# A second sort run slot by slot beside the layer-0 experts

**Profile.** How to read it: one execution, slowest core, us unless ns; L and a number is a source line. 1 busy time by engine, 2 the same in 40 slices (tenths; PEclk the granted TensorE clock), 3 DMA queues, 4 the chain that set the end, 5 groups by cost and what they waited for, 6 DMA issues and landing times. The chain is left out here.

```text
span 3059.8 us, 45569 instructions
## 1 busy us (share of the span) xinstructions
PE 2156.8 (70%) x14802; PEld 1671.4 (55%) x14802; DVE 1706.2 (56%) x3852; ACT 1348.1 (44%) x3180; POOL 1664.8 (54%) x1594
## 2 busy tenths in 40 slices
PE   4486392564599996486411588777775399999998
PEld 4362152453466664363211476666654267999996
DVE  7889545898311224889766666666675830111113
ACT  4368334774212221268604327767664031343433
POOL 0246564566477777877731573777773226344441
PEclk9999696777599997599855798888887589999999
DMA  3140033300422223144212344666662123356335
GB/s 92 60 127 1 18 66 73 57 1 1 85 56 50 38 44 93 39 134 91 49 53 60 69 138 155 197 216 216 215 215 93 49 85 91 123 195 223 123 122 131
DMA packets 184621, 301.62 MB, mean 99 GB/s; under 512 B 90827, under 2 KB 143678, under 8 KB 174121
## 3 DMA queue, kind: packets, MB, share of 16 engines
q1 hardware_dynamic: 105308, 168.04, 18.5%
q0 software_dynamic: 79168, 131.91, 16.1%
HBM read 266.22 MB, written 105.72 MB: 122 GB/s over the span
## 5 line engine op out<-in xcount | busy, mean ns | idle before, releaser
L1892 POOL DMA_INDIRECT ge_near<-gat_src,s_other x512 | 529.5, 1034 | 164.3 <-issue 159.1
L3292 POOL DMA_INDIRECT he_buf<-wh_dram,s_other x400 | 390.2, 976 | 164.5 <-issue 120.0
L982 POOL DMA_INDIRECT pl_table<-s_key,s_other x272 | 305.6, 1124 | 255.6 <-DMA pl_table<-s_key,s_other 177.2
L2787 ACT ACTIVATE x_hT<-bank,x_w 128x128 f32<-128x128 f32 x448 | 164.4, 367 | 262.6 <-PE bank L2729 231.4
L3412 ACT ACTIVATE he_buf<-he_buf,he_e 128x128 f32<-128x128 f32 x800 | 236.4, 387 | 2.5
L2729 PEld LDWEIGHTS bank<-x_xT,x_w 128*128 128x128 f32 x1792 | 208.7, 192 | 2.8
L2729 PE MATMUL bank<-x_xT,x_w 128*128 128x128 f32 x1792 | 208.9, 275 | 0.0
L2739 PE MATMUL bank<-x_w,x_hT 128*128 128x256 f32 x896 | 202.5, 379 | 0.0
L3524 DVE SCALAR_TENSOR_TENSOR he_buf<-he_buf,he_cont 128x256 f32<-128x256 f32 x375 | 182.8, 488 | 28.8 <-issue 0.4
L2274 DVE TENSOR_TENSOR XN<-bank,arena 125x256 f32<-125x256 f32 x100 | 42.5, 425 | 279.5 <-PE bank L2237 279.5
L2225 PE MATMUL bank<-XT,arena 128*128 128x500 f32 (+1 forms) x448 | 180.4, 556 | 14.9 <-ACTq L2255 8.1
(11 more groups left out here) (750 smaller groups left out, 5675.2 us busy)
## 6 DMA issues: line engine op xcount, KB each, us to landing
he_result<-he_buf SPq DMA_DIRECT2D x25, 2080.0 KB, 7.8
XN<-s_a_dram SPq DMA_DIRECT2D x57, 512.0 KB
x_y<-XN SPq DMA_DIRECT2D x24, 448.0 KB
ge_near<-gat_src,s_other POOLq DMA_INDIRECT x512
x_x<-zero SPq DMA_DIRECT2D x1, 7196.0 KB, 42.6
x_xs<-x_x SPq DMA_DIRECT2D x56, 128.5 KB, 2.1
he_buf<-wh_dram,s_other POOLq DMA_INDIRECT x400, 2.8
arena<-x_y SPq DMA_DIRECT2D x2, 2800.0 KB
```

The source lines that it names most:

```text
L982: pool.indirect_dma_start(out=self.table, out_offset=bass.IndirectOffsetOnAxis(ap=self.goal[:, c:c + 1], axis=0), in_=self.val[:, c:c + 1] ...
L1892: pool.indirect_dma_start(out=G[:, c, 0:HF + H], out_offset=None, in_=m.gat_src, in_offset=bass.IndirectOffsetOnAxis(ap=ed.other[:, c:c + ...
L2787: act.activation(self.hT[u % 2][:, f, :], m.ps[f % 4][:, 0:TS], ACT.Gelu, bias=self.rb1[u % self.B][:, f:f + 1]).then_inc(self.racted, 1)
L3292: pool.indirect_dma_start(out=buf[j][:, c, 0:HF + H], out_offset=None, in_=m.wh_dram, in_offset=bass.IndirectOffsetOnAxis(ap=ed.other[:, t ...
```

**Old kernel.**

| what | before |
|---|---|
| median of three runs | 3062.56 us (3061.65 to 3066.47) |
| the profiled execution, time and span | 3061.53 us, span 3059.8 us |
| mean granted TensorE clock | 0.852 of full speed |
| busy: TensorE, VectorE, ScalarE, GpSimd | 2156.8, 1706.2, 1348.1, 1664.8 us |
| experts' VectorE adds (line 2274) | 100, mean 425 ns, first at 846.75 us |
| gathers `ge_near<-gat_src` | 512, busy 529.5 us, first at 847.8 us, last at 1541.6 us |

**Computes.**

```python
h = (x_flat @ W_gat).reshape(M, HEADS, NUM_EXPERTS)          # layer 0: attention over edges, for the gates
e = leaky_relu(a_src[src] + a_dst[dst], negative_slope=0.2)
e_max = segment_max(e, dst); ee = exp(e - e_max[dst])
denom = segment_sum(ee, dst); agg = segment_sum(h[src] * (ee / denom[dst]), dst)
...
for ei in range(4):                                           # layer 0: four dense experts, FF width 512
    hh = gelu(x @ W1[ei] + b1[ei])
    out = out + g[..., None] * (hh @ W2[ei] + b2[ei])
...
m = segment_max(e, src); ex = exp(e - m[src])                 # layer 1: sums over edges by src
denom = segment_sum(ex, src); agg = segment_sum(alpha[:, :, None] * Wh[dst], src)
```

**Modification.** The second sort becomes a class of its own, `SortBeside`, and runs in numbered slots. Every tile's second product of an expert and every half of a chunk's first product is followed by one slot of the sort on TensorE, VectorE and ScalarE; slots left after the experts run by themselves. The counting sort no longer keeps the table of counts of all 401 columns and no longer scans it: it counts each block's total, keeps the running base of a block, and in the rank phase builds the one-hots of a block a second time, multiplies them into that block's counts and scans those alone. The experts' chunks have two tiles instead of four (first products of 250 columns, not 500), their weights take a ring of two, and their results leave through a small buffer instead of `XN`. The four parts of the logits' sums go from 128, 80, 176 and 128 columns to 128, 128, 144 and 112; parts 0 and 1 are placed at slots 86 and 150. The semaphores behind which GpSimd gathers now follow the experts' events alone. The diff, cut:

```diff
+class SortBeside(Sort):
+    FIRST = 6
+    USES = 5
...
+        self.rank_at = self.FIRST + self.nb + 7
+        self.move_at = self.rank_at + self.USES * self.nb + 5
+        self.slots = self.move_at + 2 * (self.nm + 2)
...
+    def block_of(self, n):
+        return divmod(n - self.rank_at, self.USES)
+    def bank(self, t, use):
+        return self.ring[(t * self.USES + use) % 3]
...
+    def vector_a(self, dve, t):
+        return dve.tensor_tensor(self.wide(self.oa[t % 2]), self.pairs(self.a2[:, at(t, BC), :], BC, 128),
+                                 self.row(BC, 128), ALU.is_equal)
+    def vector_b(self, dve, t):
+        return dve.tensor_tensor(self.wide(self.ob[t % 2][:, :, :]), self.pairs(self.b2[:, at(t, BC), :], BC, KB),
+                                 self.row(BC, KB), ALU.is_equal)
+    def vector_count(self, dve, t):
+        if t >= 2:
+            dve.wait_ge(self.used1, t - 1)
+        self.vector_a(dve, t)
+        self.vector_b(dve, t).then_inc(self.hot1, 1)
+    def vector_again(self, dve, t):
+        if t < 2:
+            dve.wait_ge(self.used1, self.nb)
+        self.vector_a(dve, t)
+        self.vector_b(dve, t).then_inc(self.hot2, 1)
...
+    def vector_base(self, dve, t):
+        now, high, rest = self.now[:, :], self.high[t % 2][:, :], self.rest[t % 2][:, :]
+        if t:
+            dve.tensor_tensor(now, now, self.tots[:, (t - 1) * KB:t * KB], ALU.add)
+            dve.drain()
+        dve.tensor_copy(high, now)
+        dve.drain()
+        dve.tensor_tensor(rest, now, high, ALU.subtract)
+        dve.drain().then_inc(self.based, 1)
+    def vector_within(self, dve, t):
+        dve.wait_ge(self.counted, t + 1)
+        dve.tensor_tensor_scan(self.within[t % 2], self.go_on, self.bank(t, 0)[:, :], 0.0, ALU.mult, ALU.add)
+        dve.drain().then_inc(self.scanned, 1)
...
+    def vector_slot(self, dve, n):
+        nb = self.nb
+        a = n - self.FIRST
+        if 0 <= a < nb - 2:
+            self.vector_count(dve, a + 2)
+        elif a == nb:
+            self.vector_again(dve, 0)
+            self.vector_turned(dve, 0)
+        elif a == nb + 1:
+            self.vector_totals(dve)
+            self.vector_again(dve, 1)
+        elif a == nb + 3:
+            self.vector_starts(dve)
+            self.vector_turned(dve, 1)
+        elif n == self.rank_at - 1:
+            self.vector_within(dve, 0)
+        elif n >= self.rank_at:
+            t, use = self.block_of(n)
+            if t < nb:
+                if use == 2 and t + 1 < nb:
+                    self.vector_within(dve, t + 1)
+                elif use == 3:
+                    self.vector_choose(dve, t)
+                    if t + 2 < nb:
+                        self.vector_base(dve, t + 2)
+                elif use == 4 and t + 2 < nb:
+                    self.vector_again(dve, t + 2)
+                elif use == 0 and 1 <= t < nb - 1:
+                    self.vector_turned(dve, t + 1)
+            elif n == self.rank_at + self.USES * nb:
+                twice = lambda x: x.unsqueeze(2).broadcast_to((128, self.cols, 2))
+                dve.tensor_scalar(self.val2, twice(self.ed.other[:, :]), float(N - 1), -self.MID, ALU.min, ALU.add)
+                self.vector_places(dve)
+                for t in range(2):
+                    self.vector_move(dve, t, t)
+            elif n > self.move_at:
+                t, h = divmod(n - self.move_at, 2)
+                if h == 1:
+                    if t + 2 < self.nm:
+                        self.vector_move(dve, t + 2, t + 2)
+                    elif t + 2 < self.nm + 2:
+                        self.vector_move_start(dve, t + 2 - self.nm)
+    def tensor_slot(self, pe, n):
+        m, nb = self.m, self.nb
+        a = n - self.FIRST
+        if 0 <= a < nb:
+            self.tensor_count(pe, a)
+        elif a == nb + 2:
+            pe.wait_ge(self.tot_kept, 1)
+            pe.wait_ge(self.row_ready, 1)
+            pe.matmul(m.ps[6][:, 0:1], m.low[:, :], self.rsum[:, :], start=True, stop=True).then_inc(self.row_sum, 1)
+        elif n == self.rank_at - 3:
+            self.tensor_again(pe, 0)
+        elif n == self.rank_at - 2:
+            self.tensor_same(pe, 0, 0)
+        elif n == self.rank_at - 1:
+            self.tensor_same(pe, 0, 1)
+        elif n >= self.rank_at:
+            t, use = self.block_of(n)
+            if t < nb:
+                if use < 2:
+                    self.tensor_same(pe, t, use + 2)
+                elif t + 1 < nb:
+                    if use == 2:
+                        self.tensor_again(pe, t + 1)
+                    else:
+                        self.tensor_same(pe, t + 1, use - 3)
+                if use < 4:
+                    self.tensor_rank(pe, t, use)
+            elif n >= self.move_at:
+                self.tensor_half(pe, *divmod(n - self.move_at, 2))
...
+    def tensor_again(self, pe, t):
+        out = self.bank(t, 0)[:, :].rearrange("p (b c) -> p c b", c=BC)
+        self.bank_free(pe, t, 0)
+        pe.wait_ge(self.hot2, t + 1)
+        pe.wait_ge(self.based, t + 1)
+        pe.matmul(out[:, 0, :], self.m.ident16[:, :], self.rest[t % 2][:, :], start=True, stop=True)
+        for c in range(BC - 1):
+            last = pe.matmul(out[:, c + 1, :], self.oa[t % 2][:, c, :], self.ob[t % 2][:, c, :],
+                             start=True, stop=True)
+        last.then_inc(self.counted, 1)
...
+    def scalar_slot(self, act, n):
+        nb = self.nb
+        if n == self.FIRST + nb:
+            act.wait_ge(self.used1, nb)
+            act.copy(self.tots[:, 0:512], self.ring[0][:, :])
+            act.copy(self.tots[:, 512:nb * KB], self.ring[1][:, 0:nb * KB - 512]).then_inc(self.tot_kept, 1)
+        elif n == self.rank_at - 2:
+            self.scalar_mask(act, 0, 0)
+        elif n == self.rank_at - 1:
+            self.scalar_mask(act, 0, 1)
+        elif n >= self.rank_at:
+            t, use = self.block_of(n)
+            if t < nb:
+                if use < 2:
+                    self.scalar_mask(act, t, use + 2)
+                elif use > 2 and t + 1 < nb:
+                    self.scalar_mask(act, t + 1, use - 3)
+            elif n == self.rank_at + self.USES * nb:
+                act.wait_ge(self.negated, 1)
+                for h in range(2):
+                    self.scalar_half(act, 0, h)
+            elif n >= self.move_at:
+                t, h = divmod(n - self.move_at, 2)
+                if t + 1 < self.nm + 2:
+                    self.scalar_half(act, t + 1, h)
...
-            small = Arena(m.XT, K2 * N)
-            s1 = Sort(m, next_edges, *next_lists, small.take, arena.all[:, 0:(COLS1 + 1) * KB])
-            PARTS = ((0, 128), (128, 208), (208, 384), (384, 512))
-            dec = m.sb("ge_dec", [128, 192, H])
+            s1 = SortBeside(m, next_edges, *next_lists, arena.take)
+            PARTS = ((0, 128), (128, 256), (256, 400), (400, 512))
+            dec = m.sb("ge_dec", [128, 144, H])
+            SPREAD_AT, PART_AT = 64, (86, 150)
...
+                    n = 0
+                    for q in range(ex.CHUNKS):
+                        ex.store(sp, q)
+                        if q % ex.PER == ex.PER - 1 and q // ex.PER < 2:
+                            ex.load(sp, (q // ex.PER + 2,))
+                        for n in range(n, n + ex.CT + ex.tiles_of(q)):
+                            if n == s1.rank_at:
+                                s1.starts(sp)
+                            if s1.keys_due(n) is not None:
+                                s1.keys(sp, s1.keys_due(n))
+                        n += 1
+                        if q == 28:
+                            keep(0)
+                        elif q == 44:
+                            keep(1)
...
-                        if 6 <= c < 280:
-                            ex.behind(pool, 1.25 * c - 6.8)
-                        elif 328 <= c < 354:
-                            pool.wait_ge(s1.kept1, 2 + math.floor((c - 324) * 0.856))
-                        elif 382 <= c < 456:
-                            pool.wait_ge(s1.masked, 4 + math.floor((c - 380) * 1.33))
-                        elif 466 <= c < 512:
-                            pool.wait_ge(s1.used4, 4 + math.floor((c - 463) * 0.61))
+                        if c >= 10:
+                            ex.behind(pool, math.floor(c * 2 * ex.CT * ex.CHUNKS / (nb * BC) - 4))
...
-                    ex.vector(dve, 0)
-                    ex.vector(dve, 1)
-                    s.spread(dve)
-                    dve.drain()
-                    ex.vector(dve, 2, beside(0))
-                    ex.vector(dve, 3, beside(1))
-                    dve.wait_ge(ex.freed, 4 * (NCH + 1))
-                    s1.vector(dve)
+                    s1.vector_begin(dve)
+                    n = 0
+                    for q in range(ex.CHUNKS):
+                        for j in range(ex.CT):
+                            if j < ex.tiles_of(q):
```

(270 more changed lines are left out.)

190 lines of the change are left out of this document (added).

**Outcome.** Slower: a run takes 0.72% more time than it did.

The kernel with the change takes 3081.61 us (median of 10 runs, 3074.84 to 3087.78); beside it, the kernel before takes 3060.13 us (10 runs, 3050.78 to 3066.47). The ratio is 1.0072, with a 95% interval of 1.0059 to 1.0086: slower by some 21.5 us, or 0.7%.

The account below looks back on a forecast made before the run. GpSimd's 512 gathers were taken to bound the kernel here; some 11 us from dropped scans cancels against second one-hots and block scans, and the tail gains 5 us, giving 3058 us, range 3040 to 3082.

Parts of the forecast that it names:

- That the gathers bind, and not the sort: Where the change acts, GpSimd's 512 gathers, from 847.8 to 1541.6 us, hold the kernel, not the experts or the sort.
- The sort was expected to end near 1500 us: Sort spread over the experts' matmuls: with stalls between slots it ends near 1500 us, where it was, off the path.
- The tail: Logits' last two parts after the last gathers: 34.2 us should become some 29 us with 144 and 112 columns, gaining 5.
- That the gathers end near 1543 us again: All 512 gathers stay; dropped scans and added sort work about cancel, so the gathers end near 1543 us as before.
- the long scans: Scans over the table of counts, gathers' pitch 1.67 us beside them; dropping them gives back some 11 us.
- the second building of the one-hots: In the new sort: building one-hots twice and scanning block by block takes about as much as the some 11 us given back.
- the pitch beside count, ranks and moves: Time per gather: 1.25 us beside the experts, 1.31 beside ranks, 1.46 beside moves.
- The named way to the slower side: Slots average over 3.2 us, not some 2.8; sort ends near 1560 us, tail some 25 us later, 3082 us; slower 0.29.

**Why the prediction was wrong.**

**The main cause.** The change is slower because GpSimd's 512 gathers, which set the end of this stage, meet more and worse stalls by VectorE. A gather that starts while VectorE runs an operation with both inputs in SBUF stands until that operation is over. The sum of these delays rose from 46.2 to 70.4 us, and the last gather moved from 1541.6 to 1564.9 us. Shown by a pair of runs: with the number row that VectorE compares with to build the one-hots of the count and the moves held in PSUM, the builds became almost twice as long (2.28 us instead of 1.23), the count's delays fell from 18.0 to 0.0 us, and the kernel fell from 3081.61 to 3060.86 us (21.5 and 3.6 us above the kernel before, each beside its own runs of it); with the same float32 row in SBUF, and builds just as long, the count's delays were 37.2 us and the kernel took 3131.18 us. The Trainium skill, "SBUF — State Buffer", section "Who interferes with whom", states that a VectorE instruction with two SBUF inputs contends with a GpSimd instruction that reads SBUF; the pair of runs agrees, with 0.0 and 37.2 us. The same section reports of an earlier probe that `tensor_tensor` did not stall a DMA; here it holds up the indirect gathers, and the measurement decides.

**That the gathers bind, and not the sort: right.** VectorE waits for the last gather both before (26.10 us) and after (136.3 us). The sort was expected to end near 1500 us; in the changed kernel it ends near 1425, so the turns of experts and sort work better than forecast, and it is worth nothing, since it only lengthens that wait.

**The tail: right in its direction, and a little too large.** A gain of 5 us was forecast from the smaller last two parts; 34.16 us became 30.55, a gain of 3.6.

**That the gathers end near 1543 us again: wrong, and this is the step that failed.** It set the long scans that go, some 11 us, against the second building of the one-hots and the block scans, "about as much", and took the pitch beside count, ranks and moves to stay. The scans did give back 11.7 us. The second building cost 14.4, some 3 us more than the 11 that it was set against. The new block scans cost nothing: of the 24 gathers that started in one, none was late, which fits that one of their inputs is in PSUM. But the count, with the same 25 first builds, cost 18.0 us of delays instead of 7.2, and the same moves 25.1 instead of 15.1: these 20.8 us the prediction put at nothing. The sum, 14.4 + 10.8 + 10.0 - 11.7 = 23.5 us, is nearly all of the 24.2 us by which the delays grew. The prediction carried each stage's pitch over with its work; what a stall costs is a matter of timing. In the kernel before, the builds followed each other every 1.47 us, in step with the gathers, which began 0.07 us into the short build (0.42 us) and lost 0.22 us each. With an expert's step between them three builds of four start 2.2 us after the one before, and the fourth 2.9. A gather freed by the end of a build takes 0.8 us more and 0.30 us of issue, so the next begins some 1.1 us after that end; the next build, of 1.23 us, has often just begun then (2.2 - 1.23 = 1.0 us), and the gather waits it out. That the turns make this rhythm was tried: with the sort's slots after the last expert the delays at the count's builds were 6.1 us instead of 17.9, a move cost 0.55 us instead of mostly 1.1 to 1.3, and the last gather started at 1537.2. That kernel took 3092.78 us all the same, because there the sort ended at 1584 us, after the gathers.

**The named way to the slower side (slots over 3.2 us, the sort after the gathers, 3082 us): its time came true, its cause did not.** The slots ran ahead of the forecast. That the range of 3040 to 3082 us just holds the measured 3081.61 is therefore luck, and 3058 us as the likeliest case rested on the failed step.

**Open.** Some 2 us of the 21.3 us of the span arise after this stage and were not looked into. With the row in PSUM GpSimd had one pause of 17.04 us while the experts' results were read back, before a gather at which the other four kernels pause for 1.4 to 2.0 us; what makes it, and in how many executions, was not tried. Whether it explains the wide spread of that kernel (3052.71 to 3073.06 us) is therefore a guess.

**What to carry to other kernels.**

When GpSimd issues the transfers that set the end, look beside it for VectorE operations whose inputs both lie in SBUF, and for `tensor_scalar` within SBUF: each may hold up a gather that begins in it, and moving such work to another time can cost more than the work itself. Add up the gathers' lengths over their median before and after, by what VectorE does when each begins; idle time and issue don't show it. An input in PSUM freed the gathers although the float32 row made VectorE's builds slower, and it pays as long as VectorE has time to spare (here it waited 136.3 us for the last gather, and still 78.2 us with the row in PSUM).

**What the runs showed of the hardware that was not expected.**

- Stalls of two engines can fall into step: 44 of the 47 gathers that began during a long one-hot build were late, in the count by some 0.8 us each (17.9 us over 22 gathers), though hardly a gather waits for another engine (158.4 of the 162.7 us of their gaps are issue).
- A build of 128x2048 with one input as float32 in PSUM takes 2.28 us, and as float32 in SBUF 2.28 to 2.29 us, against 1.23 us with all in float16; the input's place costs VectorE nothing, but decides whether GpSimd stands.
- Float32 scans with both inputs in SBUF hold the gathers too (11.0 us of lateness in the 17 gathers that began in the long scans of the kernel before), while none of the 24 gathers that began in a scan with one input in PSUM was late in the kernel after; these scans read float16 beside the bank, so the type was not tried apart.
- `tensor_scalar` on 128x2048 with one full input in SBUF held all 32 gathers that began in it, to 0.81 or 0.82 us past its end.
